# A graph network on one core: the root of the next deviations ahead of seven row norms on scalar

**Trace summary.** The page is one execution under the profiler, slowest core; times in us unless marked ns, Lnnn a source line. Parts: engine busy times, 40 slices in busy tenths (PEclk is TensorE's granted clock), DMA queues, the critical chain, the costliest instruction groups (busy, mean ns, idle before and its releaser), DMA issues.

```text
span 1041.9 us, 10955 instructions
## 1 busy us (share of the span) xinstructions
PE 699.8 (67%) x2896; PEld 447.3 (43%) x2896; DVE 817.5 (78%) x2176; ACT 614.2 (59%) x1396; POOL 569.3 (55%) x506
## 2 busy tenths in 40 slices
PE   3555665575553079989887998308999987668740
PEld 2434544454442045555554665205555553234320
DVE  3589999889885686878899975677888878789851
ACT  1669999799796637447576542573646643335421
POOL 3767777777702788884000000278888324567773
PEclk9658787677665579899999899658989988888985
DMA  8276765765533312233433542342221411132210
GB/s 210 82 236 186 227 199 176 219 189 169 181 98 122 113 64 65 65 118 110 159 111 113 158 149 67 93 138 64 90 85 52 162 51 34 44 108 67 89 34 24
DMA packets 87741, 122.99 MB, mean 118 GB/s; under 512 B 14174, under 2 KB 66826, under 8 KB 87679
## 3 DMA queue, kind: packets, MB, share of 16 engines
q1 hardware_dynamic: 69455, 99.35, 30.1%
q0 software_dynamic: 15680, 21.55, 7.4%
q10 hardware_dynamic: 2544, 1.38, 0.6%
HBM read 87.79 MB, written 45.04 MB: 127 GB/s over the span
## 4 chain that ended last, share of the span: by engine, by line
DVE 34%; PE 27%; ACT 16%; POOL 8%; DMA 7%; issue 5%; SPq 1%; DVEq 0%; ACTq 0%; POOLq 0%
PE ps_y L703 17%; ACT stage L784 9%; DVE ys L1096 5%; DVE work L1268 5%; POOL xs L456 4%; DVE st L1045 4%; POOL xd L456 3%; DMA stage<-in_x 3%; DVE st L1077 3%; DVE stage L1039 2%; DVE ys L1241 2%; DVE st L1035 2%; PE ps_k L693 2%; DVE opT L1268 2%; DMA out<-stage 2%
## 5 line engine op out<-in xcount | busy, mean ns | idle before, releaser
L784 ACT ACTIVATE stage<-stage,nm,rs 128x128 f32<-128x128 f32 x800 | 318.7, 483 | 16.3 <-DVE nm L1030 16.3
L703 PE MATMUL ps_y<-work,wr 128*128 128x512 f32 (+1 forms) x528 | 246.9, 601 | 56.7 <-DVE work L1268 56.7
L456 POOL DMA_INDIRECT xs<-h_table,posI x98 | 119.9, 1223 | 215.0 <-DMA h_table<-ys 185.4
L703 PEld LDWEIGHTS ps_y<-work,wr 128*128 128x128 f32 x528 | 102.1, 207 | 165.8 <-DVE work L1268 79.3
L521 POOL DMA_INDIRECT out<-xd,outI x98 | 116.6, 1190 | 98.0 <-ACT xd L800 69.7
L456 POOL DMA_INDIRECT xs<-x_table,posI x98 | 122.8, 1253 | 70.8 <-DMA x_table<-xd 41.2
L1268 DVE SCALAR_TENSOR_TENSOR work<-typB,xs 128x896 f32<-128x896 uint8 x132 | 142.5, 1086 | 19.7 <-PE ps_y L703 10.1
L703 PE MATMUL ps_y<-opT,wr 128*128 128x512 f32 (+1 forms) x256 | 119.5, 592 | 19.2 <-DVE opT L1268 19.2
L456 POOL DMA_INDIRECT xs<-in_x,srcI x98 | 103.3, 1054 | 47.7 <-issue 27.4
L456 POOL DMA_INDIRECT xd<-in_x,dstG x98 | 104.9, 1070 | 30.0 <-issue 29.3
L1035 DVE BATCH_NORM_STATS2 st<-stage 128x6 f32<-128x128 f32 x400 | 82.5, 278 | 30.9 <-DMA stage<-in_x 30.8
(11 more groups left out here) (206 smaller groups left out, 1146.0 us busy)
## 6 DMA issues: line engine op xcount, KB each, us to landing
stage<-in_x SPq DMA_DIRECT2D x39, 640.0 KB, 4.0
out<-stage SPq DMA_DIRECT2D x39, 640.0 KB, 3.0
xs<-alpha_rows SPq DMA_DIRECT2D x28, 448.0 KB, 5.2
x_table<-xd SPq DMA_DIRECT2D x14, 448.0 KB, 3.0
h_table<-ys SPq DMA_DIRECT2D x14, 448.0 KB, 3.5
work<-in_src SPq DMA_DIRECT2D x13, 448.0 KB, 5.4
ys<-in_edge_attr SPq DMA_DIRECT2D x6, 896.0 KB, 8.6
sameB<-same_rows SPq DMA_DIRECT2D x42, 112.0 KB
```

The costliest lines, as they stand in the source:

```text
L456: nc.gpsimd.indirect_dma_start(out=buf[:, t, :], out_offset=None, in_=table, in_offset=bass.IndirectOffsetOnAxis(ap=idx[:, t:t + 1], axis= ...
L703: mm = pe.matmul(ps_y[:, u, lo:hi], wr[:, r, :], rows, start=(r == 0), stop=(r == R - 1))
L784: ins = a.activation(slot(c)[:, r, :], slot(c)[:, r, :], ACT.Identity, bias=nm[:, h, n:n + 1], scale=rs[:, h, n:n + 1])
```

**Old kernel.**

- median of 3 runs: 1038.75 us (1036.52 to 1040.09)
- the profiled execution: 1043.64 us, its span 1041.9 us
- busy over the span: PE 67%, vector (DVE) 78%, scalar (ACT) 59%, GpSimd (POOL) 55%
- chain that ended last: DVE 34%, PE 27%, ACT 16%, POOL 8%, DMA 7%
- scalar's root, L778: 55 times, 309 ns mean; idle before it 78.8 us, ended by DVE L1025
- norms of bulk rows, L784: 800 times, 483 ns mean
- norms of xd rows, L800: 196 times, 481 ns mean

**Computes.**

```python
def _layernorm(x, axis=-1, eps=1e-05):
    m = jnp.mean(x, axis=axis, keepdims=True)
    v = jnp.var(x, axis=axis, keepdims=True)
    return (x - m) / jnp.sqrt(v + eps)

# layer 0
h = x @ W_node.T + b_node
e = edge_attr @ W_edge.T + b_edge
msg = (h[src] + e) @ W_msg.T + b_msg
s = segment_sum(msg, dst, n)
x = _layernorm(x + s / maximum(deg, 1)[:, None])
# layer 1, twice: relations by edge type, softmax over the edges of a target
xw = einsum('nf,rfg->rng', h, W)
out_j, out_i = xw[edge_type, src], xw[edge_type, dst]
alpha = segment_softmax(leaky_relu(out_i @ q + out_j @ k), dst)
h = relu(segment_sum(alpha[:, None] * out_j, dst) + b)
# end
x = _layernorm(x + h)
```

**Patch.** In a turn, scalar's wait for the next deviations and its root now stand ahead of the seven norms of the xs rows; they stood behind them. The norms read the scales of the current half of `nm` and `rs`, the root writes the other half of `sd`.

```diff
                 if g:
                     turned_out(cols_of(ys, g - 1))
                     bulk_norm(k, 1, range(BR // 2, BR))
-                    norm_rows(xs, g - 1, h, XS, a_norm)
                 if g < NG:
                     act.wait_ge(b_sum, k + 2)
                     root(k + 1, 0, W).then_inc(b_sd, 1)
+                if g:
+                    norm_rows(xs, g - 1, h, XS, a_norm)
             query_scores_out(0, NG - 1)
```

**Outcome.** The kernel needs nearly the same time, 0.45% more.

| | before | after |
|---|---|---|
| median of 42 runs each | 1038.77 us | 1042.97 us |
| ratio, 95% interval | | 1.0045 [1.003, 1.006] |
| span of the profiled execution | 1041.9 us | 1046.2 us |
| scalar's first to last root of the messages turns | 72.72 to 317.45 = 244.7 us | 73.28 to 321.60 = 248.3 us |
| of that the first seven turns | 126.7 us | 132.7 us |

The profiled executions of these two kernels took 1043.64 and 1047.99 us, each some 5 us more than its median.

What follows compares the result with a forecast made beforehand. The prediction took a two-turn loop through slot store and reload to bind some five early turns, GpSimd's gathers later. Adding 3 to 5 us, less one to three absorbed and 0.4 returned, gave +2 us: 1040.8 us, between 1036.3 and 1046.

Steps and rivals of the forecast that it cites:

- its three classes: Chances for the whole kernel: faster by over 0.3% 0.15, within 0.3% 0.45, slower by over 0.3% 0.40.
- the norms had filled waiting time: Messages stage: scalar's 2.7 us of xs norms mostly filled its wait for vector's deviations; now it idles until 107.78.
- the round over two turns would be 38.4 us: Messages turns: 21.4 + 0.3 + 2.8 + 13.86 = 38.4 us for two turns, against 36.4 before.
- two of its terms: In the two-turn loop: 13.86 us of bulk norms, and 21.4 us from their end through store, reload, statistics to root.
- some five early turns: Early messages turns, where the slot loop was to bind; the longer loop adds 3 to 5 us there.
- the gathers would absorb one to three microseconds: Later messages turns: chain goes through GpSimd's gathers, scalar has slack, so one to three us of the loss vanish.
- the last turn would give 0.4 us back: Last messages turn: scalar arriving first no longer delays vector, giving back about 0.4 us.
- The rival named in the prediction: Scalar's work binds, 13 turns regain 0.66 us, gathers cap some: 1034.5 us; faster by over 0.3% had 0.15.

**Why the prediction was right, and where it was off.**

The prediction was 1040.8 us, 2 us slower than before, between 1036.3 and 1046 us; it gave 0.45 to a change within 0.3% and 0.40 to one slower by more than 0.3%. Measured were 1042.97 us against 1038.77 us, 4.2 us or 0.45% slower: inside the range and on the side forecast, but twice the forecast change, and in the second likeliest of its three classes.

The main cause. Three slots hold the bulk chunks, and a loop of waits runs through them over two turns: root, bulk norms, store of a slot, its reload, statistics, the root two turns on. This loop is called the round here. The seven xs norms of 2.7 us stood outside that round, in the gap in which scalar waited for vector's deviations; behind the root they stand inside it. The round became 38.1 to 39.0 us, 19.3 a turn in the mean, against 18.1 a turn for the first seven turns before. Three measurements show it. In the changed kernel the chain that ended last goes through a slot's store and reload six times, once in every second turn, and no longer through GpSimd's gathers. With the chunks' stores left out, which takes about 3 us from the round, the new order was no longer slower than the old one: 1034.81 and 1038.21 us, its stage 238.1 and not 244.9 us, where with the stores it was 1042.97 and 1038.77 us. And with four of the seven norms put back ahead of the root, the ratio to the kernel before fell from 1.0045 to 0.9978 [0.9952, 1.0003], and two turns took 36.0 and 36.7 us where they had taken 38.4 and 39.0 us.

Point by point:

- That the norms had filled waiting time, and scalar would now idle first: right. Its wait for deviations in the stage grew from 4.1 to 27.5 us.
- That the round over two turns would be 38.4 us, 19.2 a turn: right, 38.4 to 39.0 us in four of the five rounds and 38.1 us in one. In part this was luck, as two of its terms were off to opposite sides. In the round shown scalar's way from the first bulk norm to the last took 14.6 us and not 13.86 us, since it waited 0.63 us for TensorE's transposes. From there to the root, by store, reload and statistics, it took 20.8 us and not 21.4 us (the lines read give 21.46).
- That it would bind in "some five early turns" and add 3 to 5 us: too small. The chain holds the round from the second turn to the twelfth of 13, and GpSimd's gathers, the chain's main part from 155 to 277 us before, left the chain. The first seven turns, which before did not yet wait long for gathers, took 132.7 and not 126.7 us: 6.0 us.
- That the gathers would absorb one to three microseconds: right in size, though not by scalar's slack. The last six turns had included waits of up to 4.2 us for gathered rows; these went, and the turns took 115.6 and not 118.1 us: 2.4 us back, as a turn of the round is a little shorter (19.3 us) than a turn with the gathers in the chain was (19.7 us).
- That the last turn would give 0.4 us back, since the earlier root would no longer delay vector: wrong in sign. In the last turn scalar already waited for vector's deviations before the change, 2.12 us, so an earlier root had nothing to give; now it waited 3.66 us. From this root to the next bulk norms it then took 2.9 us, where it had been 1.7 us: the xs norms (2.7 us) take longer than the 1.38 us that scalar had waited there for vector, which first makes the row positions and then the scales. The stretch from the last root to the next one grew by 1.2 us.

Sum of the two traces: 6.0 - 2.4 + 1.2 = 4.8 us, near the 4.2 us of the medians. The predicted sum was +2 us. The mechanism and the side were right; two terms were mis-sized, the number of turns in which the round binds, and the last turn. That the late turns gave back about what was forecast, by another way than the one forecast, was luck.

The rival named in the prediction, some 4 us faster, was that slot reloads seldom bind, scalar's own work does, and each turn gets back the 0.66 us that scalar waited for vector's scales. That wait did go, from 10.8 to 0.8 us in the stage, but the round outweighed it. With the stores left out in both orders the new one's stage was 6.8 us shorter; but there GpSimd's gathers, and not scalar's work, set the turn, so the rival's own gain was never measured.

A second rival, that the later copy of the query scores holds up TensorE, had the largest new wait of TensorE on its side (4.6 to 23.2 us). With the copy put first that wait fell to 1.2 us and the kernel still took 1042.98 us, 1.0071 [1.0047, 1.0095] of the kernel before in the same series.

**What to carry to other kernels.**

Before moving an instruction "ahead because another engine waits for it", find what then stands behind it, and whether that lies in a buffer's round trip (use, store, reload, use). Work that nobody waits for belongs between the end of one round and the wait that opens the next, as much of it as that wait is long. A wait that has grown, as TensorE's did by 19 us here, is not thereby the cause: take it away and see whether time comes back.

**What was not expected of the hardware.**

Nothing on the chip itself. In the schedule: the 14 stores of 640 KB cost the old order nothing that could be measured (1.0015 [0.9991, 1.004] without them), though a slot's store takes 3.0 us of a round; it was then TensorE that waited, 17.7 us, for gathered rows. And GpSimd's last xs gather of the stage started at 277.86 us before the change and at 279.80 us after it: the gathers moved by 1.9 us when scalar's and vector's turns moved by up to 6 us. In the stage until 290 us GpSimd waited for other engines for only 3.1 us before the change and 3.8 us after it. Whether a fourth slot would make the new order pay was not tried.
